# The common paths of two engines laid behind branches not taken, and the first turns ahead of a flag's load

**Profile.** One profiled execution on the slowest core, in us unless ns is written; L12 is line 12 of the kernel. 1 busy time (PEld: TensorE's weight loads), 2 busy tenths in 40 slices (PEclk: granted clock), 3 DMA queues, 4 the chain that ended last, 5 costly groups with the idle time before them and its releaser, 6 DMA issues.

```text
span 1148.2 us, 29382 instructions
## 1 busy us (share of the span) xinstructions
PE 1100.3 (96%) x11069; PEld 533.7 (46%) x11069; DVE 530.8 (46%) x1606; ACT 899.1 (78%) x1399; POOL 131.5 (11%) x215
## 2 busy tenths in 40 slices
PE   9699999978999999999999999999999999799997
PEld 5367666653434444444444444444444434455553
DVE  7999999987131131221221311311312223466563
ACT  3577655756898998998989989989989897467674
POOL 1353566632000000000000000000000000000000
PEclk9899999989899999999999999999999999899999
DMA  4389999960221221221311312212212210323230
GB/s 162 135 282 394 409 404 384 347 269 0 74 98 58 82 87 57 85 85 57 106 64 59 111 57 79 91 57 82 87 57 89 80 59 2 113 71 122 74 122 23
DMA packets 33609, 145.57 MB, mean 127 GB/s; under 512 B 4576, under 2 KB 11788, under 8 KB 32396
## 3 DMA queue, kind: packets, MB, share of 16 engines
q1 hardware_dynamic: 33548, 144.83, 35.0%
HBM read 91.11 MB, written 53.71 MB: 126 GB/s over the span
## 4 chain that ended last, share of the span: by engine, by line
PE 73%; POOL 10%; issue 10%; DVE 5%; ACT 2%; POOLq 1%; DMA 0%; SPq 0%; ACTq 0%; DVEq 0%
PE ps L691 31%; PE ps L705 27%; POOL x_all L1210 4%; PE ps L867 3%; POOL arena L1201 3%; POOL x_all L1201 3%; PE ps L876 3%; PE ps L891 3%; PE ps L687 1%; PE ps L585 1%; PE ps L618 1%; PE ps L619 1%; PE ps L646 0%; PE ps L733 0%; ACT L1085 0%
## 5 line engine op out<-in xcount | busy, mean ns | idle before, releaser
L1102 ACT ACTIVATE arena<-ps 128x400 f32<-128x400 f32 (+4 forms) x864 | 610.0, 761 | 70.0 <-PE ps L691 41.5
L691 PE MATMUL ps<-arena 32*128 32x400 f32 (+1 forms) x3072 | 386.6, 547 | 2.1 <-ACT arena L1102 2.1
L705 PE MATMUL ps<-arena 128*18 128x200 f32 x6144 | 337.0, 337 | 0.0
L705 PEld LDWEIGHTS ps<-arena 128*18 128x18 f32 x6144 | 142.2, 97 | 263.2 <-issue 118.8
L1568 DVE COPY arena<-ps 128x400 f32<-128x400 f32 x32 | 18.4, 575 | 376.2 <-PE ps L705 376.2
L691 PEld LDWEIGHTS ps<-arena 32*128 32x128 f32 (+1 forms) x3072 | 127.6, 177 | 133.5 <-ACT arena L1102 101.7
L602 PE MATMUL ps<-wv_s,arena 128*128 128x128 f32 (+1 forms) x768 | 96.4, 278 | 4.0 <-DMA arena<-ctxT_dram 3.8
L602 PEld LDWEIGHTS ps<-wv_s,arena 128*128 128x128 f32 (+1 forms) x768 | 88.0, 186 | 25.0 <-DMA arena<-ctxT_dram 11.8
L607 PE MATMUL ps<-arena,wk_s 128*128 128x482 f32 (+1 forms) x192 | 85.1, 578 | 0.0
L1142 ACT ACTIVATE arena<-ps,arena 128x400 f32<-128x400 f32 x64 | 37.9, 592 | 55.3 <-PE ps L867 55.2
L1584 DVE TENSOR_TENSOR xo<-ps,x_all 100x128 f32 (+1 forms) x32 | 9.3, 291 | 124.6 <-PE ps L687 124.6
(11 more groups left out here) (177 smaller groups left out, 955.2 us busy)
## 6 DMA issues: line engine op xcount, KB each, us to landing
arena<-v_d SPq DMA_DIRECT2D x30, 864.0 KB, 4.4
arena<-ctxT_dram SPq DMA_DIRECT2D x32, 722.0 KB, 8.6
arena<-k_d SPq DMA_DIRECT2D x30, 722.0 KB, 4.1
v_d<-arena SPq DMA_DIRECT2D x22, 864.0 KB, 9.9
k_d<-arena SPq DMA_DIRECT2D x22, 722.0 KB, 11.0
arena<-cw_d SPq DMA_DIRECT2D x8, 1600.0 KB, 6.3
v_d<-x_all SPq DMA_DIRECT2D x10, 864.0 KB, 11.4
k_d<-x_all SPq DMA_DIRECT2D x10, 722.0 KB, 12.4
```

The costliest lines, as they stand in the source:

```text
L691: return nc.tensor.matmul(ps[0:m, bank, 0:4 * T], kT[u][lo:lo + 32, t * 128:t * 128 + m], qbd[u][lo:lo + 32, :, :], start=True, stop=True)
L705: last = nc.tensor.matmul(ps[32 * j:32 * j + 2 * VW, ACC, un * 200:un * 200 + 200], vst[u][0:m, t, c:c + 2 * VW], pexp[t % 3][0:m, o:o + 200],
L1102: nc.scalar.activation(pexp[t % 3][0:m, 4 * T * lo:4 * T * hi].rearrange("p (a n) -> p a n", a=hi - lo), ps[0:m, bank:bank + hi - lo, 0:4 ...
```

**Old kernel.**

| what | value |
|---|---|
| median of 3 runs | 1149.44 us (1148.58 to 1149.62) |
| profiled execution: its time, its span | 1150.03 us, 1148.2 us |
| busy, share of the span: PE, ACT, DVE, POOL | 96%, 78%, 46%, 11% |
| stage one, the recurrence's start to its last step | 27 to 244 us |
| last product of the attention ends, first of the experts begins | 976.94, 983.52 us |
| squares of the first chunk on ACT | 16.51, for 1.06 us |
| chain that ended last, by engine | PE 73%, POOL 10%, issue 10%, DVE 5%, ACT 2% |

**Reference program.**

```python
def step(state, rkv):                        # recurrent attention, 16 heads of 8x8 state, 100 steps
    r_t, k_t, v_t = rkv                      # k, v: l2-normed projections; r: sigmoid
    err = einsum('bhij,bhj->bhi', state, k_t) - v_t
    state = dec * state - et * (err[..., :, None] * k_t[..., None, :])
    n = maximum(sqrt(sum(state * state)), 1e-08)
    state = state * where(n > max_norm, max_norm / n, 1.0)
    return state, einsum('bhij,bhj->bhi', state, r_t)
x = layernorm(x + attn(x))
x = layernorm(x + softmax(q @ k.T / sqrt(8)) @ v @ Wo + bo)     # k, v of ctx, 1444 tokens
h = relu(x @ w1[e] + b1[e]); h = relu(h @ w2[e] + b2[e]); h = h @ w3[e] + b3[e]
x = layernorm(x + sum_e cw[..., e:e + 1] * h)                   # all 8 experts, weights of the top 2
```

**Patch.** TensorE's branch on the second flag is turned round: the experts stand directly behind the branch (`If(1 - redo)`), and the path that does the attention again, followed by a second copy of the experts, stands in the `Else`. ScalarE's branch on the first flag is turned round in the same way. The first five evacuations and turns, the first squares and their sums stand ahead of the flag's load. `pw` and `pwi` lie beside each other in one tile, and one multiplication with twice the columns doubles both; the reciprocal is taken of one power only. VectorE's own branches, GpSimd's, SyncE's and ScalarE's second stay as they were.

```diff
+AHEAD = 5
-        pw = view(carve((T + 1) * Q4), (T + 1) * Q4).rearrange("p (t h) -> p t h", h=Q4)
-        pwi = view(carve((T + 1) * Q4), (T + 1) * Q4).rearrange("p (t h) -> p t h", h=Q4)
+        pw2 = view(carve(2 * (T + 1) * Q4), 2 * (T + 1) * Q4).rearrange("p (s t h) -> p s t h", s=2, h=Q4)
+        pw, pwi = pw2[:, 0, :, :], pw2[:, 1, :, :]
...
-            with pe.If(redo):
+            def experts():
+                pe.wait_ge(experts_in, 16 * 5)
+                for i in range(NI + 3):
...
+                tokens_last(NG - 1)
+
+            with pe.If(1 - redo):
+                experts()
+            with pe.Else():
                 with pe.Fori(0, B) as b:
...
                 pe.wait_ge(again, 11)
-            pe.wait_ge(experts_in, 16 * 5)
-            for i in range(NI + 3):
...
-            tokens_last(NG - 1)
+                experts()
...
             def span(k, after=True):
-                for i in range(FIRST[k], FIRST[k] + 3 * (SPANS[k][1] - SPANS[k][0])):
+                for i in range(max(FIRST[k], AHEAD), FIRST[k] + 3 * (SPANS[k][1] - SPANS[k][0])):
                     evacuate(i, *UNITS[i])
-                square(k, after)
-                if k == 0:
+                if k:
+                    square(k, after)
+                else:
                     act.wait_ge(sig_done, 2)
                     nc.scalar.activation(root_eta[:], root_eta[:], ACT.Sqrt).then_inc(sig_done, 1)
                 root(k)
...
             act.wait_ge(vbuf_set, 1)
+            for i in range(AHEAD):
+                evacuate(i, *UNITS[i])
+            square(0, True)
             act.wait_ge(clip_flag, 1)
             may_clip = act.value_load(flags[0:1, 0:1], min_val=0, max_val=1)
...
-            with act.If(may_clip):
+            with act.If(1 - may_clip):
+                span(0)
+                span(1)
+                follow(events, True)
+            with act.Else():
                 span(0, False)
...
-            with act.Else():
-                span(0)
-                span(1)
-                follow(events, True)
...
-            link(V.memset(pw[:, 0, :], 1.0))
+            link(V.memset(pw2[:, :, 0, :], 1.0))
...
             link(V.tensor_scalar(pw[:, 1, :], dec_eff[:], 1.0, None, ALU.add))
+            link(V.reciprocal(pwi[:, 1, :], pw[:, 1, :]))
             m = 1
             while m < T:
                 w = min(m, T - m)
-                link(V.tensor_tensor(pw[:, m + 1:m + 1 + w, :], pw[:, 1:1 + w, :],
-                                     pw[:, m:m + 1, :].broadcast_to([128, w, Q4]), ALU.mult))
+                link(V.tensor_tensor(pw2[:, :, m + 1:m + 1 + w, :], pw2[:, :, 1:1 + w, :],
+                                     pw2[:, :, m:m + 1, :].broadcast_to([128, 2, w, Q4]), ALU.mult))
                 m *= 2
-            link(V.reciprocal(pwi[:, :, :], pw[:, :, :]))
+            for i in range(AHEAD):
+                turn(i, *UNITS[i])
+            sum_squares(0)
...
-                turns(0, 3)
-                sum_squares(0)
-                turns(3, 5)
                 norm(link, 0, False)
```

More of the change, by code:

```diff
@@ L923, in _ @@
-            tokens_last(NG - 1)
+            def experts():
+                pe.wait_ge(experts_in, 16 * 5)
+                for i in range(NI + 3):
+                    if i < NI:
+                        layer1(i)
+                    if i == 1:
+                        post_out(B - 1, ACC)
+                    if 1 <= i <= NI:
+                        layer2(i - 1)
+                    if i >= 3:
+                        layer3(i - 3)
+                    for n in range(1, NG):
+                        at = i - prepared_at(n)
+                        if at == 8:
+                            weights_first(n)
+                    for n in range(1, NG):
+                        at = i - prepared_at(n)
+                        if at == 3:
+                            transposed(n)
+                        if at == 5:
+                            logits(n)
+                    if i >= E + 4 and i % E == 4:
+                        tokens_last(i // E - 1)
+                tokens_last(NG - 1)
@@ new lines, in _ @@
+            with pe.If(1 - redo):
+                experts()
+            with pe.Else():
+                with pe.Fori(0, B) as b:
+                    pe.wait_ge(g_in, 32 * b + 32)
+                    pe.wait_ge(g_qbd, b + 1)
+                    passed(pe)
+                    for n in range(NU):
+                        if n >= SS:
+                            pe.wait_ge(g_read, NU * b + n - SS + 1)
+                            passed(pe)
+                        scores(0, n).then_inc(g_score1, 1)
+                    for n in range(NU + SS):
+                        if n < NU:
+                            if n < SS:
+                                pe.wait_ge(g_read, NU * b + NU - SS + n + 1)
+                            else:
+                                pe.wait_ge(g_dif, NU * b + n - SS + 1)
+                            passed(pe)
+                            scores(0, n).then_inc(g_score2, 1)
+                        if n >= SS:
+                            pe.wait_ge(g_exp, NU * b + n - SS + 1)
+                            passed(pe)
+                            pv_unit(0, n - SS).then_inc(g_pv, 1)
+                    pe.wait_ge(g_quot, b + 1)
+                    passed(pe)
+                    cross_out(6).then_inc(g_posted, 1)
+                pe.wait_ge(again, 3)
+                turn_tokens(0, 0).then_inc(again, 1)
+                pe.wait_ge(again, 5)
+                gate_logits(0, 1).then_inc(again, 1)
+                pe.wait_ge(again, 9)
+                turn_weights(0, 1).then_inc(again, 1)
+                pe.wait_ge(again, 11)
+                experts()
@@ L1351, in _ @@
                 for k in range(NSP):
-                    for i in range(FIRST[k], KV_UP_TO[k]):
+                    for i in range(max(FIRST[k], AHEAD), FIRST[k] + 3 * (SPANS[k][1] - SPANS[k][0])):
                         turn(i, *UNITS[i])
-                    for i in range(KV_UP_TO[k], FIRST[k] + 3 * (SPANS[k][1] - SPANS[k][0])):
-                        turn(i, *UNITS[i])
-                    sum_squares(k)
+                    if k:
+                        sum_squares(k)
                     norm(link, k, True)
```

**Effect.** The edit saved 0.81% of the run time.

The kernel after took 1139.78 us (median of 4 runs, 1138.74 to 1140.91), the one before in the same session 1149.53 us: a ratio of 0.9919, 95% interval 0.9907 to 0.9930. The predicted 1145.6 us lies 5.8 us above the measured time, and its range, 1142.8 to 1149.0, missed it.

A forecast was written before the change was run, and what follows sets the result against it. The prediction took VectorE's first stretch of the recurrence to bound the start and TensorE the end of the attention. It summed 1149.4 - 3.8 (gap) + 0 (start) = 1145.6 us, range 1142.8 to 1149.0.

The forecast's parts named there:

- the sign of the whole: Whole kernel: faster by over 0.2% at 0.66, within 0.2% at 0.27, slower by over 0.2% at 0.07.
- A load with no jump was taken at 2.5 to 3 us: TensorE between attention and experts: idle 6.58 us, a load without jump takes 2.5 to 3, so the gap shrinks about 3.8.
- The stage after the gap was to move as a whole: Experts, after the gap: the stage is paced by TensorE and moves as a whole.
- Behind the squares ScalarE was to pay 1.5 to 2 us for the load of the first flag: Start: after squares at 17.5, flag load 1.5 to 2 us, then roots until 20.9 to 21.3; nearly no gain, 0.5 either way.
- ScalarE's own jump over the second flag's path was to let the gain through: Before the experts' first rectification: ScalarE, jump still 3.7 us, is ready at 979.6, about when the product would come.
- The shorter reciprocal of the powers was to fall into time in which VectorE waits: Start, VectorE: the shorter reciprocal falls into waiting time, part of a start that gains nearly nothing.

**Why the prediction was wrong.**

The main cause of the measured outcome is the gap between attention and experts. TensorE stood idle 6.58 us there behind a jump over a long path, and 0.62 us once the experts stood directly behind the branch. With TensorE's branch turned round and nothing else the kernel took 1143.59 us against 1149.89. The prediction had the jump as the cause and the sign of the whole, but it took nearly half of the gap for the load of the flag. It missed by size, in three terms that all err the same way.

- *A load with no jump was taken at 2.5 to 3 us, so that the gap would shrink by 3.8 us.* This is the largest mis-sized term. The gap without the jump is 0.45 to 0.62 us and shrinks by 6.0. VectorE's row already spoke against a load of 2.5 us or more: it paid 1.54 us for load and jump together, behind a reciprocal of 2.68 us that ran while the flag was ready. On TensorE the flag was written at 974.30, 2.64 us before TensorE's last product ended; that the load ran in that time is an inference from the short gap. With TensorE's skipped path cut to one wait, load and taken jump kept, the gap was 0.58 us: nearly all of it came with the length of the path jumped over. How much of the 6.0 us was the waiting of the code's fetch for a 1.6 MB transfer then under way stays open; the fetch came 3.6 to 4.1 us into the gap, as that transfer ran out.
- *The stage after the gap was to move as a whole.* It also became 1.3 us shorter. Before, the engine came out of the gap with the granted clock at 0.50 and the first product took 1.67 us, then at 0.67; after, it took 0.91 us at 1.00. With TensorE's branch put back as the only thing undone, both came back: a gap of 6.27 us and products of 1.67 and 1.58 us. Over all traces the stage took 157.5 to 158.1 us behind the three long gaps and 156.2 to 156.7 us behind the five short ones. The trace of the kernel before showed the slow restart already (1.67 us for a product that takes 0.83 later), but the prediction priced the gap by its idle time only.
- *Behind the squares ScalarE was to pay 1.5 to 2 us for the load of the first flag, so that the start would gain nothing.* The load was not seen at all: squares end at 17.16, the table of roots starts at 17.18. So the roots ended at 18.87 us instead of the 20.8 to which the prediction's own terms add up, or later, and the recurrence started 2.16 us earlier. Had the jump stayed, ScalarE would have stood 2.53 us at this place; with its branch put back alone the recurrence started at 27.45, later than before the change. With that branch turned round alone, without the new order, it started at 27.24. What layout and order bring comes from both; the prediction counted both, and had the load behind them wrong.
- *ScalarE's own jump over the second flag's path was to let the gain through.* Right, but with luck: ScalarE began 0.04 us after the first product's end, having been idle 2.65 us. At the 3.7 us that the prediction put on this jump it would have come about 1 us late; it cost at most 2.65 us.
- *The shorter reciprocal of the powers was to fall into time in which VectorE waits.* Right: with the reciprocal put back alone the recurrence started at 24.94 us against 24.95.

Of the 2.16 us, 0.82 were given back inside the recurrence. From its first step to its last sum it took 216.8 us in the kernel before and in the three variants with VectorE's code of before, and 217.6 to 217.7 us in the kernel after and the three variants with the new one, however early it began (at 27.45 us too). The loss comes in four pieces of 0.2 us at steps 16 apart. Its cause was not tested.

The three terms give 6.0 + 1.3 + 1.3 = 8.6 us, against 9.75 measured with an uncertainty of about 1.3. Of the last microsecond no run tells whether it belongs to the change; the kernel before alone varied by 3.3 us over 13 runs.

**What to carry to other kernels.**

Here the price of a branch lay in how far away its target was: put the path that is taken directly behind it, and look at the idle time of "issue" behind every flag. Where a path must be jumped over, a short one cost nothing to be seen. Look also at what the DMA queues carry at that moment, since the code that the jump needs comes over them. A flag's load can run while the engine still works, so put work ahead of it, and put both together, since either alone may only move a wait. Price a gap of TensorE with the products after it too, and not by the idle time alone: here they ran at half the clock for 2 to 4 us.

**What the runs showed of the hardware.**

A taken jump over a long path cost TensorE 6.0 us, with a 1.6 MB transfer under way, and ScalarE 2.5 us (12.32 against 9.87 us, and 2.53 us of idle time); over a path of one wait it cost TensorE nothing to be seen. The load of a flag without a jump cost ScalarE 1.10 us from the writing of the flag when it was idle, and 0.02 us behind the squares. In each of the eight traces a block of code on q8 came within 0.5 us of the end of that transfer, 3.6 to 4.1 us after the attention's last product. After idle times of 6.27 to 6.71 us TensorE came back at the half clock, with a first product of 1.67 us; after 0.45 to 0.62 us it came back at the full one, with 0.91 us.
